# A token mixer's start-up: a wait in the queue of loads, a high part read from PSUM, and TensorE turning the identity

## The chip, the cores and the metric

The kernel runs on the 8 cores of one Trainium2 chip, cores 0 to 3 on one die and 4 to 7 on the other. Each core computes 8 of 64 sequences, with all weights loaded by itself; the cores exchange nothing. The metric is the device time of the slowest core, in microseconds (us). Engines: TensorE (PE) multiplies, ScalarE (ACT), VectorE (DVE) and GpSimd (POOL) do elementwise work, SyncE (SP) issues most loads.

## What is computed

The inputs are token numbers of 64 sequences of T = 128 tokens. The core of the reference:

```python
def _layer(x, W_in_l, cw, cb, WB, WC, Dv, Wo, g, b):
    x_in, x_gate = jnp.split(x @ W_in_l.T, 2, axis=-1)       # D = 256 -> 2 x INNER = 2 x 512
    xc = causal depthwise convolution of x_in (4 taps) + cb
    u = _silu(xc)
    h_t = 0.95 * h_(t-1) + 0.05 * (u @ WB.T)_t               # N = 64 states, scanned over the tokens
    y = (hs @ WC.T + Dv * u) * _silu(x_gate)
    z = y @ Wo.T + x
    return layer norm of z, times g, plus b

x = tok_emb[tokens] + pos_emb[:T]
for l in range(4):
    x = _layer(x, ...)
h = x + bucketed attention of norm(x)
h = h + a linear layer on fp8-rounded norm(h)
```

(The convolution, the recurrence and the last lines are put in words here.)

## The kernel before

A core works on its 8 sequences in groups of two (GT = 256 tokens, G = 4 groups). Activations of the layers lie with channels on the partitions: `x_res` holds the residual as two chunks of 128 channels. A step `i` is one group in one layer, 16 steps in all; `layer_body(i)` on each engine is its share of the steps i to i - 3, software-pipelined. All orders are written out by hand, one list for each engine, with semaphores between them. The attention and the last layer follow the 16 steps.

Products run in single-pass fp32 (float32r): each operand is split into a high part (a copy with fewer bits, made by ACT) and a low part (the rest, made by DVE or GpSimd), and three products are summed (high by high, high by low, low by high; `three`). Weights of every layer are loaded raw and split in the same way: `high_part(w, layer)` on ACT, `low_part(w, layer)` on DVE, where `w` is `x` (the first half of W_in), `g` (the gate's half), `b`, `c` or `o`.

The start-up, up to step 0 and 1:

- SP issues the loads in this order: token numbers, `x`, positions, parameters, `g`, `b`, `c` (two halves), then the attention's key rows and eight small copies of its planes (behind `zeroed`), `o`, then the weights of layer 1, each behind the low part of its forerunner in the same raw tile.
- GpSimd issues eight gathers of embedding rows (line 354), one for each sequence, 128 rows of 1 KB. Each signals its own `gathered[n]`.
- DVE makes the low part of `x`, then adds the positions to each gathered sequence (line 1158). After the second one it makes `xl[0]`, the low part of the first group's activations (line 1162), then come the other six additions, the low part of `g`, and the 12 convolution taps of step 0 (line 861).
- TensorE turns each sequence with the identity (line 1291, `embedded(g)`, two sequences to a bank `hc[g % 2]`), then runs step 0: 12 products for the first half of x (`x_half(0)`), 12 for the second, the turns of groups 1 to 3, then two halves of the gate's products, 24 in all, behind the gate's low part, then eight products for the attention's planes (line 1352).
- ACT makes the high part of `x`, copies the turned first group out of PSUM to `x_res` (line 546, `take_embedded(0)`), makes its high part `xh[0]` from `x_res` (line 511, `split_x(0)`), then the high parts of `g`, `b` and `c`; then step 0: a tap pair for each half (line 558), the copy of group 1 and its high part, the silu of each half (lines 576 and 577), the gates (line 568), and the planes' high parts (line 610).

`x_ready` counts groups that stand in `x_res`; `emb_turned` counts turned groups.

Of the kernel before, what the change touches and what calls it, by code (L numbers as in the profile page):

```python
# [19 lines left out]
ALU = mybir.AluOpType  # L20
ACT = mybir.ActivationFunctionType
F32 = mybir.dt.float32
# [13 lines left out]
def build(nc, t, out, dims):  # L36
    SEQS, T, D, INNER, N, LAYERS, HEADS, TABLES, BITS = dims
# [3 lines left out]
    TS = 2  # L41
# [14 lines left out]
    with ExitStack() as ctx:  # L56
# [16 lines left out]
        ident = sb("ident", [P, P])  # L73
# [14 lines left out]
        x_res = sb("x_res", [P, KC, SEQS * T])  # L88
        xh = [sb(f"xh{i}", [P, KC, GT], F32R) for i in range(XB)]
        xl = [sb(f"xl{i}", [P, KC, GT], F32R) for i in range(XB)]  # L90
# [65 lines left out]
        xin, gin, hc, z, turn = halves[0:2], halves[2:4], halves[4:6], halves[6], halves[7]  # L156
# [8 lines left out]
        gathered = [sem(f"gathered{j}") for j in range(SEQS)]  # L165
# [47 lines left out]
        def tokens(s):  # L213
            return slice(s % G * GT, s % G * GT + GT)
# [79 lines left out]
        with nc.Block() as block:  # L294

            @block.sync
            def _(sp):

                def load(w, layer):
                    if layer == LAYERS:  # L300
                        src = {"x": t["wq"], "g": t["wkv"], "c": t["wf"], "o": t["wo_attn"]}[w]
                        sp.dma_start(raw_of(w, layer), src).then_inc(raw_loaded[w], 16)
                    elif w == "c":

                        for half in range(2):
                            sp.dma_start(wc_raw[half * N:(half + 1) * N, :], t["wc"][layer]).then_inc(raw_loaded["c"], 16)
                    else:
                        src = {"x": t["win"][layer][:, :, 0:INNER], "g": t["win"][layer][:, :, INNER:2 * INNER],
                               "b": t["wb"][layer], "o": t["wo"][layer]}[w]
                        sp.dma_start(raw_of(w, layer), src).then_inc(raw_loaded[w], 16)  # L310

                sp.dma_start(idx[:], t["tokens"]).then_inc(idx_loaded, 16)
                load("x", 0)
                sp.dma_start(pos[:], t["pos_emb"][0:T, :]).then_inc(pos_loaded, 16)
                sp.dma_start(par[:], t["params"]).then_inc(par_loaded, 16)
                for w in "gbc":
                    load(w, 0)
                sp.wait_ge(zeroed, 2)
                sp.dma_start(wk_rows[:], t["wk_rows"]).then_inc(wk_loaded, 16)
                for j in range(P // HD):  # L320
                    sp.dma_start(planes[j * HD:(j + 1) * HD, j * W:(j + 1) * W], t["planes"]).then_inc(wk_loaded, 16)
                load("o", 0)
                for layer in range(1, LAYERS + 1):
                    for w in PIECES if layer < LAYERS else "xgco":

                        sp.wait_ge(w_low[w], layer)
                        load(w, layer)
                    if layer == 1:

                        for j in range(HQ * TABLES):  # L330
                            sp.dma_start(protos[j * BITS:(j + 1) * BITS, j * R:(j + 1) * R], t["protos"]).then_inc(blocks, 16)
                        for tile, src in ((gain, t["ln_g"]), (shift, t["ln_b"]), (bo, t["bo"]), (bias, t["bias"])):
                            sp.dma_start(tile[:], src.partition_broadcast(P)).then_inc(rows_loaded, 16)
                        for c, name in enumerate(("logit_temp", "input_scale", "weight_scale")):
                            sp.dma_start(scal[:, c:c + 1], t[name].partition_broadcast(P)).then_inc(scal_loaded, 16)
                for b in range(SEQS):
                    sp.wait_ge(res_in, b + 1)
                    sp.dma_start(out[b:b + 1, :, :].rearrange("b t d -> t (b d)"), res[b % 2]).then_inc(out_sent[b % 2], 16)
                for q in range(2):
                    sp.wait_ge(out_sent[q], 16 * (SEQS // 2))  # L340
# [152 lines left out]
            def _(act):  # L493
# [12 lines left out]
                def split_x(s):  # L506
                    if s >= XB:

                        act.wait_ge(gin_done, PAIRS * (s - XB + 1))
                    act.wait_ge(x_ready, s + 1)  # L510
                    nc.scalar.activation(xh[s % XB][:], x_res[:, :, tokens(s)], ACT.Copy).then_inc(x_high, 1)  # L511
# [17 lines left out]
                def weights_high(i):  # L529
                    for w, layer in chores(i):  # L530
# [9 lines left out]
                                act.wait_ge(z_done, (layer - 1) * G)  # L540
                        high_part(w, layer)

                def take_embedded(g):

                    act.wait_ge(emb_turned, g + 1)
                    nc.scalar.activation(x_res[:, :, tokens(g)], hc[g % 2], ACT.Copy).then_inc(x_ready, 1)
# [213 lines left out]
                        take_projection(projections[2])  # L760

                high_part("x", 0)
                take_embedded(0)
                split_x(0)
                high_part("g", 0)
                high_part("b", 0)
                high_part("c", 0)
# [18 lines left out]
            def _(dve):  # L786
# [6 lines left out]
                def low_part(w, layer):  # L793
                    dve.wait_ge(w_high[w], layer + 1)
                    raw, high = raw_of(w, layer), high_of(w, layer)
                    if w == "c" and layer < LAYERS:
                        raw, high = raw[N:2 * N], high[N:2 * N]
                    nc.vector.tensor_tensor(low_of(w, layer), raw, high.bitcast(F32), ALU.subtract).then_inc(w_low[w], 1)
# [356 lines left out]
                for j in range(SEQS):  # L1155
                    dve.wait_ge(gathered[j], 16)
                    dve.wait_ge(pos_loaded, 16)
                    nc.vector.tensor_tensor(emb[:, j, :], emb[:, j, :], pos[:], ALU.add).then_inc(pos_added, 1)
                    if j == 1:

                        dve.wait_ge(x_high, 1)
                        nc.vector.tensor_tensor(xl[0][:], x_res[:, :, tokens(0)], xh[0][:].bitcast(F32), ALU.subtract
                                                ).then_inc(x_low, 1)
                low_part("g", 0)
                dve.wait_ge(par_loaded, 16)
                for i in range(STEPS):
# [40 lines left out]
            def _(pe):  # L1207
# [76 lines left out]
                def embedded(g):  # L1284

                    if g >= 2:
                        pe.wait_ge(x_ready, g - 1)
                    for j in range(TS):
                        pe.wait_ge(pos_added, TS * g + j + 1)
                        for k in range(KC):  # L1290
                            last = nc.tensor.transpose(hc[g % 2][:, k, j * T:(j + 1) * T],
                                                       emb[:, TS * g + j, k * P:(k + 1) * P], ident[:])
                    last.then_inc(emb_turned, 1)
# [254 lines left out]
                        project(projections[2])  # L1548

                pe.wait_ge(consts_made, 4)  # L1550
                embedded(0)
                for i in range(STEPS):
                    layer_body(i)
# [67 lines left out]
```

## Time and profile before

| | us |
|---|---|
| median of 3 runs | 381.88 (381.76 to 382.09) |
| the profiled execution | 382.68 |
| longest span in it, core 5 | 380.9 |
| shortest span in it, core 7 | 377.9 |
| TensorE busy on core 5 | 333.5 |

The profile shows one execution. Its rows are of core 5, the slowest, if not said otherwise, with times from the start of the core's span. A chain of waits is followed back from the last instruction, at each step to what released it. The timeline gives each instruction's start and duration and, in brackets, how long its engine idled before it and what released it.

### The profile page before, as it was taken

What the parts mean: (1) busy time and instruction counts of PE and PEld (TensorE: products, weight loads), DVE (VectorE), ACT (ScalarE), POOL (GpSimd) and SP (SyncE); (2) the same over time, 40 slices, a digit from 0 to 9 for tenths busy, and PEclk for the clock granted to TensorE, in tenths of its full rate; (3) what the DMA queues carried; (4) which work ended last, traced back from release to release, by engine and by line L of the source; (5) the groups of instructions that cost most, each with busy time, mean ns of one, the idle gap of its engine ahead of it and who ended that gap; (6) DMA issues with size and microseconds to landing.
All of it is one profiled execution on the core that took longest, in us unless ns stands there. A gap on an engine that the chain in (4) does not pass through costs nothing.

```text
span 380.9 us, 8454 instructions; the slowest of 8 cores (377.9 to 380.9 us)
## 1 busy us (share of the span) xinstructions
PE 333.5 (88%) x2968; PEld 308.4 (81%) x2968; DVE 325.5 (85%) x755; ACT 273.6 (72%) x690; POOL 261.0 (69%) x233
## 2 busy tenths in 40 slices
PE   0489899999999999999994999999898979997782
PEld 0379799999999999999994997777777767875671
DVE  0488889999989999999997899699989998989764
ACT  2487977779878788887763554896868686967940
POOL 6433887688887798687796594956595757657521
PEclk9999899999999999999999798999999999999987
DMA  6933042110121111101000000000000000000000
GB/s 122 265 90 98 15 99 71 29 57 23 34 71 31 55 57 35 49 3 55 2 3 0 0 2 3 1 3 2 3 0 15 2 16 1 15 12 5 16 15 28
DMA packets 8474, 13.35 MB, mean 35 GB/s; under 512 B 2032, under 2 KB 4208, under 8 KB 8432
## 3 DMA queue, kind: packets, MB, share of 16 engines
q1 hardware_dynamic: 8048, 11.76, 11.1%
q0 software_dynamic: 384, 1.05, 1.0%
q8 instruction: 24, 0.39, 0.4%
q14 instruction: 18, 0.15, 0.1%
HBM read 11.75 MB, written 1.05 MB: 34 GB/s over the span
## 4 chain that ended last, share of the span: by engine, by line
PE 47%; DVE 34%; issue 6%; ACT 5%; POOL 5%; DMA 3%; DVEq 0%; POOLq 0%
PE bank L1218 25%; PE bank L1279 11%; DVE lmax L933 4%; DVE lsum L949 4%; PE bank L1234 4%; DVE nmx L960 3%; DVE u_all L941 2%; DVE gate_all L941 2%; ACT x_res L670 2%; POOL emb L354 2%; PE bank L1250 2%; PE bank L1252 2%; DMA emb<-in_tok_emb,idx 2%; DVE qv L997 2%; DVE nt L920 2%
## 5 line engine op out<-in xcount | busy, mean ns | idle before, releaser
L861 DVE SCALAR_TENSOR_TENSOR u_all<-bank,par,u_all 128x254 f32<-128x254 f32 (+2 forms) x192 | 77.0, 464 | 1.7 <-ACT u_all L558 1.5
L1218 PE MATMUL bank<-xh,win_h 128*128 128x256 f32 x256 | 54.4, 295 | 1.4 <-ACT xh L511 1.4
L1218 PE MATMUL bank<-xl,win_h 128*128 128x256 f32 x256 | 52.7, 288 | 0.0
L1218 PE MATMUL bank<-xh,win_l 128*128 128x256 f32 x256 | 52.7, 288 | 0.0
L670 ACT ACTIVATE x_res<-bank,nmx 128x128 f32<-128x128 f32 x128 | 45.8, 397 | 5.5 <-DVE nmx L960 5.4
L367 POOL TENSOR_TENSOR ul_all<-u_all,uh_all 128x512 fp32r<-128x512 f32 x32 | 41.4, 1295 | 8.2 <-ACT u_all L577 8.2
L373 POOL TENSOR_TENSOR yl<-u_all,yh 128x512 fp32r<-128x512 f32 x32 | 41.1, 1297 | 4.4 <-ACT yh L519 4.3
L1218 PEld LDWEIGHTS bank<-xh,win_h 128*128 128x128 f32 x256 | 41.2, 198 | 1.9 <-issue 1.8
L1218 PEld LDWEIGHTS bank<-xh,win_l 128*128 128x128 f32 x256 | 41.1, 197 | 0.0
L1218 PEld LDWEIGHTS bank<-xl,win_h 128*128 128x128 f32 x256 | 41.0, 197 | 0.0
L431 POOL TENSOR_TENSOR x_res<-x_res,srec 128x512 f32<-128x512 f32 x31 | 32.4, 1059 | 12.3 <-DVE srec L965 12.3
L1279 PE MATMUL bank<-wo_h,yh 128*128 128x256 f32 x128 | 36.4, 284 | 0.0
L1279 PE MATMUL bank<-wo_l,yh 128*128 128x256 f32 x128 | 36.2, 283 | 0.0
L1279 PE MATMUL bank<-wo_h,yl 128*128 128x256 f32 x128 | 36.2, 283 | 0.0
L361 POOL TENSOR_TENSOR xl<-x_res,xh 128x512 fp32r<-128x512 f32 x15 | 19.5, 1300 | 23.9 <-ACT xh L511 23.9
L558 ACT ACTIVATE u_all<-bank,par 128x256 f32<-128x256 f32 x64 | 32.7, 562 | 2.5 <-PE bank L1218 2.1
L519 ACT ACTIVATE yh<-u_all 128x512 fp32r<-128x512 f32 x32 | 20.0, 626 | 17.6 <-DVE u_all L811 17.6
L576 ACT ACTIVATE uh_all<-u_all 128x512 fp32r<-128x512 f32 x32 | 20.1, 627 | 14.5 <-DVE u_all L861 14.4
L670 ACT ACTIVATION_READ_ACCUMULATOR x_res<-bank,nmx 128x1 f32 x128 | 30.4, 237 | 0.0
L804 DVE SCALAR_TENSOR_TENSOR bank<-u_all,par,bank 128x256 f32<-128x256 f32 x64 | 29.0, 477 | 0.0
L448 POOL TENSOR_TENSOR u_all<-u_all,lrec 128x512 f32<-128x512 f32 x16 | 16.7, 1068 | 17.8 <-DVE lrec L955 17.8
L933 DVE TENSOR_REDUCE lmax<-bank 128x32 f32<-128x512 f32 x32 | 21.4, 678 | 5.1 <-PE bank L1218 5.1
(161 smaller groups left out, 1047.1 us busy)
## 6 DMA issues: line engine op xcount, KB each, us to landing
win_raw<-in_win SPq DMA_DIRECT2D x8, 512.0 KB, 5.7
wo_raw<-in_wo SPq DMA_DIRECT2D x4, 512.0 KB, 3.8
wc_raw<-in_wc SPq DMA_DIRECT2D x8, 128.0 KB, 2.8
out<-zn SPq DMA_DIRECT2D x8, 128.0 KB, 1.7
wb_raw<-in_wb SPq DMA_DIRECT2D x4, 128.0 KB, 4.9
protos<-in_protos SPq DMA_DIRECT2D x32, 0.2 KB
win_raw<-in_wq SPq DMA_DIRECT2D x1, 512.0 KB, 4.1
win_raw<-in_wkv SPq DMA_DIRECT2D x1, 512.0 KB, 4.3
```

Source lines behind the costliest of these rows:

```text
L367: nc.gpsimd.tensor_tensor(ul[s % 2][:, c], u[s % UB][:, c], uh[s % 2][:, c].bitcast(F32), ALU.subtract).then_inc(u_low, 1)
L373: nc.gpsimd.tensor_tensor(yl[:, c], u[s % UB][:, c], yh[:, c].bitcast(F32), ALU.subtract).then_inc(y_low, 1)
L431: nc.gpsimd.tensor_tensor(e2[:, j], e2[:, j], srec[:, j, :].unsqueeze(2).broadcast_to([P, HC, S]), ALU.mult).then_inc(share_in, 1)
L519: nc.scalar.activation(yh[:, c], u[s % UB][:, c], ACT.Copy).then_inc(y_high, 1)
L558: last = nc.scalar.activation(u[i % UB][:, m], xin[p][:, m % 2], ACT.Identity, bias=par[:, k_par, 16 + m:17 + m], scale=par[:, k_par, 4 * ...
L576: nc.scalar.activation(uh[i % 2][:, c], u[i % UB][:, c], ACT.Silu)
L670: last = nc.scalar.activation(e2[:, j, c, :], big[j][:, c * S:(c + 1) * S], ACT.Exp, bias=nmx[:, j, c:c + 1], accum_out=ssum[:, j, c:c + 1])
L804: nc.vector.scalar_tensor_tensor(hc[p][:, m % 2], u[s % UB][:, m], par[:, s // G, 20 + m:21 + m], hc[p][:, m % 2], ALU.mult, ALU.add).then ...
L861: nc.vector.scalar_tensor_tensor(dst[:, :, n:T], src[:, :, 0:T - n], par[:, k_par, 4 * m + 3 - n:4 * m + 4 - n], dst[:, :, n:T], ALU.mult, ...
L933: nc.vector.tensor_reduce(lmax[:, c, :], big[c][:].rearrange("p (a r) -> p a r", r=R), AX.X, ALU.max).then_inc(lmax_in, 1)
L1218: last = nc.tensor.matmul(outp, l(k), r(k), start=(n == 0), stop=(n == 3 * chunks - 1))
L1279: last = nc.tensor.matmul(z_of(s)[:, j, :], a[:, m, j * T:(j + 1) * T], w[b_][:, m, :], start=False, stop=(m == MC - 1 and n == 2), skip_g ...
```

## The change

Three edits, all in the start-up.

1. SP waits until the second gather has landed before it issues the load of `g`, and so all later loads.
2. ACT makes the first high part `xh[0]` straight from the bank that the turns filled (`embedded_high`), without the copy to `x_res`. DVE takes the low part from the same bank, and then copies the bank to `x_res` itself, which it signals with `x_ready`.
3. TensorE, once `x` has landed, turns the identity with itself 24 times into bank 7 (`turn`); nothing reads the results. Then it goes on as before.

```diff
                 sp.dma_start(par[:], t["params"]).then_inc(par_loaded, 16)
+                sp.wait_ge(gathered[TS - 1], 16)
                 for w in "gbc":
                     load(w, 0)
...
+                def embedded_high():
+
+                    act.wait_ge(emb_turned, 1)
+                    nc.scalar.activation(xh[0][:], hc[0], ACT.Copy).then_inc(x_high, 1)
...
                 high_part("x", 0)
-                take_embedded(0)
-                split_x(0)
+                embedded_high()
                 high_part("g", 0)
...
                     if j == 1:
                         dve.wait_ge(x_high, 1)
-                        nc.vector.tensor_tensor(xl[0][:], x_res[:, :, tokens(0)], xh[0][:].bitcast(F32), ALU.subtract
+                        nc.vector.tensor_tensor(xl[0][:], hc[0], xh[0][:].bitcast(F32), ALU.subtract
                                                 ).then_inc(x_low, 1)
+                        nc.vector.tensor_copy(x_res[:, :, tokens(0)], hc[0]).then_inc(x_ready, 1)
...
                 pe.wait_ge(consts_made, 4)
+                pe.wait_ge(raw_loaded["x"], 16)
+                for n in range(24):
+                    nc.tensor.transpose(turn[:, n // 2 % 2, n % 2 * T:(n % 2 + 1) * T], ident[:], ident[:])
                 embedded(0)
```

SP's queue at its start, of before (names with `in_` are tensors in memory; the third row is the load of `x`, the sixth that of `g`):

```order
L312 DMA idx<-in_tokens 128x8
L310 DMA win_raw<-in_win 128x2x512
L314 DMA pos<-in_pos_emb 128x256
L315 DMA par<-in_params 128x112
L310 DMA win_raw<-in_win 128x2x512
L310 DMA wb_raw<-in_wb 128x256
L306 DMA wc_raw<-in_wc 64x512 x2
L319 DMA wk_rows<-in_wk_rows 128x512 [waits zeroed]
```

and of the changed kernel:

```order
L312 DMA idx<-in_tokens 128x8
L310 DMA win_raw<-in_win 128x2x512
L314 DMA pos<-in_pos_emb 128x256
L315 DMA par<-in_params 128x112
L310 DMA win_raw<-in_win 128x2x512 [waits gathered1]
L310 DMA wb_raw<-in_wb 128x256
L306 DMA wc_raw<-in_wc 64x512 x2
L320 DMA wk_rows<-in_wk_rows 128x512 [waits zeroed]
```

No load has changed its place; the second `win_raw` has a wait, and all rows under it stand behind that.

TensorE's queue from its first instruction, of before:

```order
L1291 MATMUL bank<-ident,emb 128x128 [waits pos_added,consts_made]
L1291 MATMUL bank<-ident,emb 128x128
L1291 MATMUL bank<-ident,emb 128x128 [waits pos_added]
L1291 MATMUL bank<-ident,emb 128x128
L1218 MATMUL bank<-xh,win_h 128x256 [waits x_high,w_low_x]
```

and of the changed kernel:

```order
L1559 MATMUL bank<-ident 128x128 [waits raw_loaded_x,consts_made]
L1559 MATMUL bank<-ident 128x128 x23
L1297 MATMUL bank<-ident,emb 128x128 [waits pos_added]
L1297 MATMUL bank<-ident,emb 128x128
L1297 MATMUL bank<-ident,emb 128x128 [waits pos_added]
L1297 MATMUL bank<-ident,emb 128x128
L1224 MATMUL bank<-xh,win_h 128x256 [waits x_high,w_low_x]
```

The 24 turns stand ahead of the embedding's first turn, which itself stands ahead of the first product.

DVE's queue around the first low part, of before:

```order
L1158 TENSOR_TENSOR emb<-emb,pos 128x256 [waits pos_loaded,gathered1]
L1162 TENSOR_TENSOR xl<-x_res,xh 128x512 [waits x_high]
L1158 TENSOR_TENSOR emb<-emb,pos 128x256 [waits pos_loaded,gathered2]
L1158 TENSOR_TENSOR emb<-emb,pos 128x256 [waits pos_loaded,gathered3]
L1158 TENSOR_TENSOR emb<-emb,pos 128x256 [waits pos_loaded,gathered4]
```

and of the changed kernel:

```order
L1163 TENSOR_TENSOR emb<-emb,pos 128x256 [waits pos_loaded,gathered1]
L1167 TENSOR_TENSOR xl<-bank,xh 128x512 [waits x_high]
L1169 COPY x_res<-bank 128x2x256
L1163 TENSOR_TENSOR emb<-emb,pos 128x256 [waits pos_loaded,gathered2]
L1163 TENSOR_TENSOR emb<-emb,pos 128x256 [waits pos_loaded,gathered3]
L1163 TENSOR_TENSOR emb<-emb,pos 128x256 [waits pos_loaded,gathered4]
```

The copy to `x_res` has come in ahead of the six later additions, and the subtraction reads a bank instead of `x_res`.

## Rows read from the trace of the kernel before

**Rows 1.** Chain of waits, core 5, start to 50: start us, us, what.

```profile
13.37 7.35 DMA emb<-in_tok_emb,idx
...
39.38 1.28 POOL ul_all L367
...
40.70 1.11 PE bank L1234 x4
41.80 2.56 PE bank L1218 x12
```

**Rows 2.** Spans and mean granted TensorE clock of the cores.

```profile
core 1: 378.9 us, clock 0.976
...
core 5: 380.9 us, clock 0.970
```

**Rows 3.** Chain of waits of core 1, the same stretch.

```profile
40.28 0.74 PE bank L1234 x4
41.02 1.44 PE bank L1218 x12
42.45 0.44 PE bank L1267 x4
```

**Rows 4.** Busy time by window, core 5: window, length, engines (x instructions), PEclk, DMA share, GB/s.

```profile
40.00:44.00 4.00, 3.31 (x16) 3.31 (x16) 2.29 (x6) 3.98 (x9) 3.24 (x4) 0.61 0.01 1
```

**Rows 5.** Timeline of core 5, 0 to 40 us.

```profile
2.96 0.55 SPq L310 DMA_DIRECT2D win_raw<-in_win  x1
...
7.42 4.61 SPq L321 DMA_DIRECT2D planes<-in_planes  x8
...
8.76 1.06 ACT L504 ACTIVATE win_h<-win_raw 128x1024 fp32r<-128x1024 f32 x1 [6.75 <-DMA win_raw<-in_win]
...
13.45 0.42 DVE L1158 TENSOR_TENSOR emb<-emb,pos 128x256 f32<-128x256 f32 x1 [0.55 <-DMA emb<-in_tok_emb,idx]
...
14.66 0.60 ACT L546 ACTIVATE x_res<-bank 128x512 f32<-128x512 f32 x1 [4.85 <-PE bank L1291]
...
15.83 1.04 ACT L504 ACTIVATE win_h<-win_raw 128x1024 fp32r<-128x1024 f32 x1
...
16.06 0.77 PE L1218 MATMUL bank<-xh,win_h 128*128 128x256 f32 x2 [1.44 <-ACT xh L511]
...
16.56 1.43 DVE L1158 TENSOR_TENSOR emb<-emb,pos 128x256 f32<-128x256 f32 x4
...
17.60 0.61 ACT L502 ACTIVATE wc_h<-wc_raw 128x512 fp32r<-128x512 f32 x1
...
21.11 1.02 ACT L558 ACTIVATE u_all<-bank,par 128x256 f32<-128x256 f32 x2 [1.02 <-PE bank L1218]
...
22.22 4.73 DVE L861 SCALAR_TENSOR_TENSOR u_all<-bank,par,u_all 128x254 f32<-128x254 f32 x12
...
26.93 1.97 PE L1352 MATMUL bank<-planes,wk_rows 128*128 128x256 f32 x8 [0.74 <-ACT x_res L546]
26.99 0.63 ACT L576 ACTIVATE uh_all<-u_all 128x512 fp32r<-128x512 f32 x1 [0.20 <-DVE u_all L861]
...
29.63 1.29 DVE L894 TENSOR_TENSOR wp_l<-bank,wp_h 128x512 fp32r<-128x512 f32 x2 [1.46 <-ACT wp_h L610]
```

**Rows 6.** DMA view of core 5, 4 to 24 us, in 40 slices.

```profile
GB/s 102 127 180 131 192 120 108 216 286 369 375 402 397 309 281 259 292 292 271 312 178 304 240 246 213 234 184 168 156 324 332 270 53 0 0 0 0 0 0 8
...
planes<-in_planes SPq DMA_DIRECT2D x8, 2.0 KB, 5.5
```

**Rows 7.** Line 310, W_in loads issued at 22.3 and, below, at 12.5.

```profile
DMA to landing us min/median/max: 5.1/5.1/5.1
...
DMA to landing us min/median/max: 8.3/8.3/8.3
```

**Rows 8.** Chain of waits of core 2, around 43 us, at the lower clock.

```profile
43.63 0.85 PE bank L1267 x4
```

**Rows 9.** Line 354, the eight gathers of core 5.

```profile
DMA to landing us min/median/max: 6.7/7.2/8.7
```

## The prediction

> **What bounds the kernel now.** I read the chain of waits first. From 40.70 us on it runs on the tensor engine (TensorE, PE) [rows 1]; before that point it is a chain of first arrivals: the last of eight gathers lands 7.35 us after its issue at 13.37, and VectorE (DVE) then makes the gate weights' low part at 21.09. So the reader should see two regimes: a start-up of 40.7 us, and a steady part that only shifts when the start-up gets shorter. The change touches the start-up alone.
>
> To turn a shift into a time I compared cores. Core 5 leaves its start-up at 40.70 and has a span of 380.9, that is 340.2 behind the marker. Core 1 leaves at 40.28 with a span of 378.9, that is 338.6 behind [rows 1 to 3]. The 1.5 us between them are the clock: core 5 needs 2.56 us for the 12 products at 41.80 (213 ns each), core 1 needs 1.44 (120 ns) [rows 1, 3], and core 5's granted clock reads 0.61 from 40 to 44 us, a stretch that TensorE enters idle [rows 4]. This fall to the lower of the two levels (1.2 against 2.4 GHz) costs whoever gets it 1.5 us, and the slowest core has it. The profiled execution took 382.68, which is 1.8 above its longest span; the median of the three runs is 381.88, 0.8 below that execution. I sum against the profiled one and carry the difference over to the median.
>
> Within the start-up of core 5 three paths run side by side. **The tensor path**: second gather in, added at 13.45, turned, copied by ACT at 14.66, split, 24 products from 16.06 until they release ACT's second pair of taps at 21.11. **The weights' path on ACT**: the gate's, B's and C's high parts from 15.83 to 18.21, ahead of the first taps. **The gather path on DVE**: the last addition, the gate's low part, 12 taps from 22.22 to 26.95 [rows 5]. The ends meet at ACT's second silu: it starts at 26.99 and has waited 0.20 for DVE, so ACT by itself would have been there at 26.79. A gain needs both.
>
> **The change, part by part.**
>
> *The wait on SyncE (SP).* The gate's load was issued at 2.96, B's and C's right behind it [rows 5]. Now SP waits until the second gather has landed, and everything queued behind shifts: those four loads, the key rows, eight small plane loads, layer 0's output weights and layer 1's input weights. When does the second gather land? Before it did at about 13.4. What has to arrive for it is now x 0.52 MB, pos 0.13, par 0.06 and two gathers of 0.13 each, 0.97 MB. The rates of the DMA view, in steps of 0.5 us, add up to 0.73 MB by 8.5 us and to 0.97 MB at about 9.3; by 12.5 they had moved 2.1 MB, so 1.1 MB of other things had gone ahead or beside [rows 6]. So it is 9.3 at the earliest, and 13.4 if the gathers do not profit. I take 10.3, nearer to the first, as the byte count is nearer to what is left in the queues.
>
> The gate's weights then start at 10.3. A load of this size took 5.1 us with little beside it and 8.3 us behind another and among gathers [rows 7]. I take 5.1: the queue is empty and nothing is ahead, so it lands at 15.4. B and C add 0.39 MB; at the 250 to 300 GB/s of this stretch [rows 6] that is 1.3 to 1.6 us, so C is there at about 16.8, when ACT comes to it. ACT needs 2.4 us from the start of the gate's high part to the end of C's (15.83 to 18.21 before), so it runs from 15.4 to 17.8. The first taps start at 17.8 and the second pair at 18.8, against 21.11: **2.3 us sooner**. With the bounds: 9.3 gives 3.3 sooner, 13.4 gives 0.8 later at 5.1 us a load and 4.0 later at 8.3.
>
> *The high part straight from PSUM.* One ACT pass of 0.60 us (the copy at 14.66) leaves the tensor path. DVE subtracts from PSUM now, at 0.65 us for 512 elements (two in 1.29 at 29.63). It also takes over the copy to the residual, for which ACT took 0.60; I count 0.65 more on DVE, ahead of the other six additions [rows 5]. On the tensor path this is 0.6 saved; on the gather path the 0.65 is spent in time in which DVE used to wait for gathers.
>
> *The 24 turns of the identity.* They start when x has landed, 8.7 us on core 5. A turn at the lower level takes 0.85/4 = 0.21 us [rows 8], at the upper one 0.44/4 = 0.11 [rows 3], so 24 take 2.6 to 5.1. TensorE's first 24 products took 5.0 us against 2.9 at 120 ns, so they ran at the lower level nearly to their end. By this nearest row I take 4.7, until 13.4, and the upper level for what follows. They stand **ahead** of the embedding's turns in TensorE's queue, and the second addition could be ready at 10.8; so 2.6 us of this is spent on waiting. The embedding's turns then take 0.7, ACT's high part 0.6, and the products start at 14.9 and are through at 17.8, 24 by 0.12. Before, 21.07. So the tensor path gets 3.3 us shorter, and 1.0 of this is slack, as the weights' path sets 18.8.
>
> *The gather path.* The low part of x waits for the high part (14.75), takes 0.7, the copy 0.65, six additions at 0.36 (four in 1.43) 2.15: 18.3. The last gather is issued at 13.4 and took 7.35; it must land by 17.9 not to count. Layer 1's weights, half a megabyte, are gone from the stretch, 1.7 us at 300 GB/s, and so are most of the small loads; I take 18.0. The gate's low part takes 1.2, and 12 taps 4.73: they end at 24.2 against 26.95, 2.7 sooner; ACT wants them at 26.79 - 2.3 = 24.5. With 0.3 to spare this path does not decide, but it caps the gain at 2.7.
>
> The Trainium skill bears on the first wait. In "DMA: Bandwidth & Descriptors", section "Queues, rings and completion order", it says that each DMA engine alternates between the queues it has work for, a packet at a time. By that rule a backlog on SP's queue would hardly hold up the gathers' queue, and the second gather would stay at 13.4 or near it; the trace shows gathers taking 6.7 to 8.7 us beside a filled queue [rows 9], and none beside an empty one.
>
> *What is late next.* The planes used to be issued from 7.42 to 12.0 [rows 5] and took 5.5 us [rows 6]; shifted by 10.3 - 3.0 = 7.3 us the last is issued at 18.9 and in by 24.3. TensorE wants them for the products of line 1352, at 26.93 before, 24.6 now: covered by 0.3, and if the shift is 1 us longer it costs what is over. Layer 0's output weights come behind them, and ACT takes those after the results of L1352. TensorE, now early, waits for ACT's copy of the second embedding with some 2 us of idling; if its clock falls there, the 24 gate products take 1.5 us more, of which 0.74 is covered by TensorE's wait ahead of L1352 [rows 5]; the other 0.8 at most would reach ACT. I count nothing for it, as ACT has its second silu and two gates to do in that time, and keep the 0.8 for the range.
>
> **The sum.** 2.3 us off the marker of core 5; all behind shifts with it, the 1.5 us of the lower clock included, since one of eight cores will have it again. 382.68 - 2.3 = 380.4 for the profiled execution, 381.88 - 2.3 = **379.6** for the median.
>
> **The rivals.**
>
> 1. *The turns do not lift the clock.* Then 24 by 0.213 = 5.1, until 13.8; the embedding's turns 0.9, the high part 0.6 and the start 0.1 bring the products to 15.5, and they take the old 5.0: 20.5 against 21.11. The gain is 0.6 to 0.7, so **381.2**. For it: the turns at 13 to 14.6 us left the first products slow; but they were four. Beside it stands the Trainium skill, "TensorE: Matmul & The Clock Gate", section "Part 4: PE-mode transpose", by which the clock gate does not open for transposes as it does for products; no row here separates them.
>
> 2. *Slower: the gathers share the engines fairly and gain nothing.* The second one stays at 13.4. The gate's load takes 5.1 to 6 beside the last gathers and lands at 18.5 to 19.4, ACT is through with C at 21.3 to 21.9, the second taps start at 22.3 to 22.9, 1.2 to 1.8 later than 21.11: **383.4**. It decides from a landing at 12.6 on (12.6 + 5.1 + 2.4 + 1.0 = 21.1). For it: all eight gathers took 6.7 to 8.7 us, the late ones hardly less than the early ones [rows 9]. Against it: the byte count above.
>
> 3. *In between.* A landing at 11.3 to 12.5 gives 1.3 to 0.1 sooner: **380.6 to 381.8**.
>
> 4. *The clock falls on no slow core.* The marker's idle time moves by 2 us, and core 1 was spared before: 1.5 less, **378.1**.
>
> **How the numbers follow.** The forecast, with landings of 9.3 to 11.3 and 378.6 to 380.6, gets 0.55; rival 1 gets 0.15, rival 2 0.14, rival 3 0.11, rival 4 0.05. Within 0.2% is within 0.76 us, about what a measurement of this kernel can tell from no change. Rival 1 lies on its edge and is halved, as is rival 3: faster 0.55 + 0.05 + 0.07 + 0.05, some 0.70; same 0.16; slower 0.14. The range leaves out most of rivals 2 and 4: 378.4 to 382.1.
>
> **What the profile of after would show.** The second gather added near 10.8 on core 5 (rival 2: near 13.4). The 24 turns switch from 213 to 110 ns before they end, and the products behind run at 120 (rival 1: 213). ACT's gate high part at 15.4, waiting for its load, the first taps at 17.8, the marker at 38.4. The forecast would be wrong if the loads behind the wait take over 7 us, or if a queue that I called covered, the planes above all, holds TensorE at L1352.

## The result: slower by about 0.5%, where 0.6% faster was forecast

The changed kernel, called after from here on, takes 383.90 us (median of 15 runs), the kernel before on the same chip 382.13. The ratio is 1.0046, with a 95% interval from 1.0031 to 1.0061. Forecast were 379.6 and a range up to 382.1; the time lies above both. In some executions the cores of one die run at a lower clock and take longer; the medians given here include them, the ratios and the means over cores leave them out.

The profiled execution of after took 383.9. Its cores, in the view of the spans:

```profile
core 0: 378.3 us, clock 0.976
core 1: 377.3 us, clock 0.970
core 2: 382.1 us, clock 0.966
core 3: 376.7 us, clock 0.971
core 4: 382.0 us, clock 0.966
core 5: 381.8 us, clock 0.971
```

This is the first thing to see: the cores have fallen into two groups. Cores 1 and 3 are about 2 us faster than before [rows 2: 378.9 for core 1], cores 2, 4 and 5 are 1 us slower than the slowest of before, 380.9 on core 5 in its profiled execution. The mean of the eight spans over all runs is 379.5 us in both kernels (for the kernel before it comes from the 63 runs measured beside the experiments, on other chips); what grew is the distance from the fastest core to the slowest, from 2.3 us to 4.9 us in a run. Which core is last changes from run to run: each one's average lies between 379.1 and 380.2. So the change did not make the average core slower. It made the cores unequal, and the time is that of the last one.

The chain of waits of core 2 (start us, us, what), after:

```profile
4.10 4.04 DMA emb<-in_tok_emb,idx
...
9.95 9.20 DMA wc_raw<-in_wc
...
20.33 1.81 ACT u_all L564 x4
...
22.67 1.12 PE bank L1297 x4
23.79 4.88 PE bank L1224 x24
...
41.63 0.74 PE bank L1240 x4
42.37 1.43 PE bank L1224 x12
```

The second gather is in at 8.14, far sooner than the 13.4 of before. But the load of C's weights, which SyncE issues behind its wait, takes 9.20 us, and ScalarE (ACT) can begin its taps only at 20.33. The chain then does what the chain of before did not do [rows 1]: from 22.67 on it runs through 24 gate products of TensorE, which take 4.88 us. The marker, the first products of L1240 behind GpSimd's low part, comes at 41.63, later than the 40.70 of core 5 before. The fall of the clock behind the marker, 2.56 us for 12 products in [rows 1], is absent on this core.

The timeline of core 2, after (start us, us, engine and line, operation, idle time before it):

```profile
7.04 4.82 PE L1559 MATMUL bank<-ident 128*128 128x128 f32 x24 [7.04 <-DMA win_raw<-in_win]
8.16 0.55 SPq L310 DMA_DIRECT2D win_raw<-in_win  x1
...
12.32 0.60 ACT L547 ACTIVATE xh<-bank 128x512 fp32r<-128x512 f32 x1 [4.34 <-PE bank L1297]
13.07 0.47 PE L1224 MATMUL bank<-xh,win_h 128*128 128x256 f32 x2 [0.78 <-ACT xh L547]
13.38 0.40 PE L1224 MATMUL bank<-xh,win_l 128*128 128x256 f32 x2
13.56 0.68 DVE L1169 COPY x_res<-bank 128x512 f32<-128x512 f32 x1
...
17.16 1.06 ACT L505 ACTIVATE win_h<-win_raw 128x1024 fp32r<-128x1024 f32 x1 [4.24 <-DMA win_raw<-in_win]
...
19.18 0.63 ACT L502 ACTIVATE wc_hl<-wc_raw 64x512 fp32r<-64x512 f32 x1 [0.65 <-DMA wc_raw<-in_wc]
20.23 1.90 ACT L564 ACTIVATE u_all<-bank,par 128x256 f32<-128x256 f32 x4
20.29 0.42 DVE L1163 TENSOR_TENSOR emb<-emb,pos 128x256 f32<-128x256 f32 x1 [0.49 <-DMA emb<-in_tok_emb,idx]
...
21.77 4.74 DVE L866 SCALAR_TENSOR_TENSOR u_all<-bank,par,u_all 128x254 f32<-128x254 f32 x12
...
24.01 0.63 PE L1224 MATMUL bank<-xh,win_l 128*128 128x256 f32 x2
28.70 0.60 ACT L574 ACTIVATE gate_all<-bank 128x512 f32<-128x512 f32 x1 [0.47 <-PE bank L1224]
```

The tensor path was shortened as meant: the first products start at 13.07 and take 120 ns each (0.40 for a row of two). By 16.4 they are all done, almost 4 us before ACT takes what they made, because ACT stands 4.24 us in front of the gate's weights. That load was issued at 8.16 and landed at 17.16, 9.0 us for half a megabyte.

The gather path is late as well. The last gather of core 2 is added at 20.29, and VectorE's (DVE's) taps, which begin at 21.77, end at 26.5, just ahead of ACT's second silu at 26.60; on core 4 that silu even waits 0.20 for them. Over the cores the last gather lands between 18.1 and 20.4 us (mean 19.3), before it was 17.0 to 20.7 (mean 18.8). So only the first gathers gained, not the last.

The same timeline on core 1, where the gate's load was in at 13.67:

```profile
13.67 1.06 ACT L505 ACTIVATE win_h<-win_raw 128x1024 fp32r<-128x1024 f32 x1 [1.68 <-DMA win_raw<-in_win]
...
17.08 1.91 ACT L564 ACTIVATE u_all<-bank,par 128x256 f32<-128x256 f32 x4
...
19.67 4.74 DVE L866 SCALAR_TENSOR_TENSOR u_all<-bank,par,u_all 128x254 f32<-128x254 f32 x12
```

Over the eight cores the gate's high part starts at 16.1, 13.7, 17.2, 13.9, 17.1, 17.0, 15.8 and 13.9 us. On cores 1, 3 and 7 it is early, and these are cores whose marker (38.1 to 38.6) beats all of before; there VectorE's taps, from 19.67 on core 1, decide instead (on core 3 ACT's next step at 22.06 waits 0.62 for them). On 2, 4 and 5 it is late and the marker stands at 41.2 to 42.2.

What the wait does to the transfers stands in the rates of the DMA view (4 to 24 us, steps of 0.5). Core 2 before, then after:

```profile
GB/s 270 184 201 208 208 202 219 261 176 170 180 184 240 215 318 246 279 268 285 232 311 294 299 340 353 295 324 344 320 127 184 70 0 0 0 29 106 176 352 295
```

```profile
GB/s 242 178 244 239 308 358 218 180 107 148 8 41 8 86 106 258 234 133 139 117 164 174 246 297 299 266 268 204 167 148 116 209 344 401 348 377 291 70 131 217
```

From 8 to 11 us core 2 moved 0.58 MB before and 0.20 MB after. The load behind the hole doesn't catch up: 106 to 258 GB/s from 11 to 15 us, where 215 to 318 had flowed before. Adding up the same rows of all eight cores gives 0.8 to 1.1 TB/s in the hole from 9 to 11 us, against 1.9 to 2.2 before, and 0.45 MB a core less moved between 4 and 13 us (1.71 against 2.16).

### The profile page after: what moved, and what is told of

Same layout as the page of the kernel before. It is cut to its first block, busy times and chain, and to the rows that moved or that the text cites. A ratio compares the mean times of both kernels' runs of the same rounds, so it can differ in the third digit from the quotient of the medians.

```text
span 382.1 us, 8502 instructions; the slowest of 8 cores (376.7 to 382.1 us)
## 1 busy us (share of the span) xinstructions
PE 337.2 (88%) x2992; PEld 312.5 (82%) x2992; DVE 327.6 (86%) x756; ACT 272.4 (71%) x689; POOL 259.9 (68%) x233
## 4 chain that ended last, share of the span: by engine, by line
PE 48%; DVE 34%; ACT 5%; issue 5%; DMA 4%; POOL 4%; SPq 0%; DVEq 0%; POOLq 0%; ACTq 0%
PE bank L1224 25%; PE bank L1285 11%; DVE lmax L938 4%; DVE lsum L954 4%; PE bank L1240 3%; DVE nmx L965 3%; DMA wc_raw<-in_wc 2%; DVE u_all L946 2%; DVE gate_all L946 2%; ACT x_res L676 2%; DVE nt L925 2%; PE bank L1256 2%; PE bank L1258 2%; PE bank L1273 2%; PE bank L1340 1%
## 5 line engine op out<-in xcount | busy, mean ns | idle before, releaser
L432 POOL TENSOR_TENSOR x_res<-x_res,srec 128x512 f32<-128x512 f32 x31 | 32.4, 1059 | 13.4 <-DVE srec L970 13.4
L520 ACT ACTIVATE yh<-u_all 128x512 fp32r<-128x512 f32 x32 | 20.0, 626 | 16.8 <-DVE u_all L816 16.8
L449 POOL TENSOR_TENSOR u_all<-u_all,lrec 128x512 f32<-128x512 f32 x16 | 16.8, 1068 | 18.8 <-DVE lrec L960 18.8
L449 POOL TENSOR_TENSOR gate_all<-gate_all,lrec 128x512 f32<-128x512 f32 x16 | 16.8, 1072 | 11.7 <-DVE lrec L960 11.7
```

Of the source, the lines that this page charges most:

```text
L432: nc.gpsimd.tensor_tensor(e2[:, j], e2[:, j], srec[:, j, :].unsqueeze(2).broadcast_to([P, HC, S]), ALU.mult).then_inc(share_in, 1)
L449: nc.gpsimd.tensor_tensor(ev, ev, rv, ALU.mult).then_inc(p_in, 1)
L520: nc.scalar.activation(yh[:, c], u[s % UB][:, c], ACT.Copy).then_inc(y_high, 1)
```

## Experiments

My theory after the result: the wait on SyncE stops a stream of loads that all cores need at their full rate; turns and the high part from PSUM are good, but come to nothing without it. Rivals: the gathers, now first, take the engines from the gate's load; and the turns or the read from PSUM cost something themselves.

**e1: after without the wait.**

```diff
                 sp.dma_start(par[:], t["params"]).then_inc(par_loaded, 16)
-                sp.wait_ge(gathered[TS - 1], 16)
```

> The changed kernel without SyncE's wait; the high part from PSUM and the 24 turns stay. Theory A (the wait is the loss: the gate's, B's and C's loads, issued at about 8 us, take 6 to 9 us beside the other six gathers, differently on each core, and hold ScalarE): the loads are in before ScalarE comes to them, the gate's high part starts right behind the first high part, and the kernel is faster than before by 0.5 to 1.5 us, 380.7 to 381.6, with spans as close together as before. Theory B (the turns are the loss: they hold the embedding's turns up, and TensorE's later idling lets its clock fall): still 383 to 384.

It took 383.02 us, ratio 1.0010 (1.0000 to 1.0019). The distance between the cores is 3.1 us. So the wait costs some 0.36% of the time, the difference of the two ratios, but the rest of the change alone brings nothing either, where theory A had 380.7 to 381.6. Chain and timeline of core 5, the slowest in e1's profile, whose execution (384.22 us) was itself the slowest of e1's:

```profile
12.00 8.82 DMA emb<-in_tok_emb,idx
```

```profile
18.40 1.02 ACT L563 ACTIVATE u_all<-bank,par 128x256 f32<-128x256 f32 x2 [0.28 <-PE bank L1223]
...
20.73 1.26 POOL L361 TENSOR_TENSOR xl<-x_res,xh 128x512 fp32r<-128x512 f32 x1 [7.78 <-ACT xh L511]
20.85 1.42 DVE L1162 TENSOR_TENSOR emb<-emb,pos 128x256 f32<-128x256 f32 x1 [2.70 <-DMA emb<-in_tok_emb,idx]
...
23.32 4.73 DVE L865 SCALAR_TENSOR_TENSOR u_all<-bank,par,u_all 128x254 f32<-128x254 f32 x12
```

ACT's second taps start at 18.40, 2.7 us sooner than the 21.11 of core 5 in [rows 5]. VectorE waits for the last gather, and its taps start at 23.32, 1.1 later than before. The gather itself is not what is later: it landed at 20.82, and at 20.72 on core 5 before. The other microsecond is the addition behind it, which took 1.42 here, beside a pass of GpSimd (POOL) that the earlier ACT had released, and 0.42 before:

```profile
20.74 0.42 DVE L1158 TENSOR_TENSOR emb<-emb,pos 128x256 f32<-128x256 f32 x1 [1.32 <-DMA emb<-in_tok_emb,idx]
```

No run separates the two passes, so that one slowed the other is not shown. On six of the eight cores ACT's second silu now waits for VectorE, where it did on three before. The gather path has swallowed the gain.

**e2: before with the wait alone.**

```diff
                 sp.dma_start(par[:], t["params"]).then_inc(par_loaded, 16)
+                sp.wait_ge(gathered[TS - 1], 16)
```

> The kernel before plus SyncE's wait alone. Theory A: slower than before, 383 to 385, with ScalarE idle ahead of the gate's high part on the slow cores and spans 4 to 6 us apart. Theory B: as before or faster, 380 to 382, since nothing delays TensorE.

384.62 us, ratio 1.0048 (1.0030 to 1.0066), cores 5.1 us apart. The wait alone loses as much as the whole change. One row of core 2's chain:

```profile
10.12 9.70 DMA wc_raw<-in_wc
```

**e3: after without the turns.**

```diff
-                pe.wait_ge(raw_loaded["x"], 16)
-                for n in range(24):
-                    nc.tensor.transpose(turn[:, n // 2 % 2, n % 2 * T:(n % 2 + 1) * T], ident[:], ident[:])
```

> The changed kernel without the 24 turns. Theory A: on slow cores the loads decide, not the first products, so the time stays at 383 to 384.5; the first 24 products run at the lower level and end at about the same time, as they start about 1.5 us sooner. Theory B: 381 to 382.

385.27 us, ratio 1.0055 (1.0034 to 1.0077), above the 384.5 of theory A. Timeline of core 5 in e3:

```profile
13.46 0.63 PE L1224 MATMUL bank<-xh,win_l 128*128 128x256 f32 x2
```

Without the turns the first products take 213 ns (0.63 for a row of two), with them 120 ns on all eight cores of after. The turns do lift the clock; against after the difference in the whole is inside the intervals. ACT waits for weights in either.

**e4: who makes the gate's load slow?** In after, the gathers from the third on wait until C's weights have landed, so that nothing runs beside the load except B's and C's.

```diff
+                    if n == TS:
+                        pool.wait_ge(raw_loaded["c"], 32)
```

> The changed kernel with GpSimd's gathers three to eight held back until C's weights have landed, one look. If the gathers are what makes the loads behind the wait slow (theory A's cause), the gate's load takes 4 to 5 us and lands at 12.5 to 13.5 on every core. If it is something else (the loads of all cores restarting at once, or memory itself), it still takes 6 to 9 us on some cores. The total is longer, by 2 to 4 us, as the last gather comes later.

One execution, 391.58 us, as the gathers are late. The gate's load, issued at 9.3 to 10.0, still took 4.7 to 6.8 us (mean 6.0), against 6.2 to 9.0 (mean 7.3) in after. The rates of core 0, and its load:

```profile
GB/s 70 193 147 135 194 174 202 211 355 197 0 0 0 0 8 102 147 172 168 143 143 152 268 338 227 169 124 115 176 110 411 414 209 147 205 53 49 127 160 201
```

```profile
DMA to landing us min/median/max: 6.6/6.6/6.6
```

The load was issued at 9.49. Nothing moves until about 11, and then, up to 15, 102 to 172 GB/s, with no gather beside it. So the second half of the expectation holds. By these two executions the gathers account for some 1.3 us of the mean load, an estimate; the empty start and a low rate stay without them. Why one core gets 4.7 us and another 6.8 in the same execution, this run doesn't tell.

**e5: after with 32 more turns in TensorE's idle time**, ahead of the last sequence's embedding.

```diff
+                            if g == G - 1:
+                                for n in range(32):
+                                    nc.tensor.transpose(turn[:, n // 2 % 2, n % 2 * T:(n % 2 + 1) * T], ident[:], ident[:])
```

> The changed kernel plus 32 further turns of the identity in TensorE's idle time behind the turns of the third group, so that the clock stays at the upper level for the gate's 24 products. Theory A1 (on slow cores the loss has a second half: TensorE idles, its clock falls, the gate's products at 213 ns and the key products behind them stand on the chain and hold ScalarE): the products run at 120 ns, and the time falls by 1 to 1.5 us against the changed kernel, to 382.0 to 383.3. Theory A2 (the late loads alone decide, the slow products are covered): no change, 383.5 to 384.5.

383.14 us against 382.24, ratio 1.0033 (1.0018 to 1.0048). The intervals don't tell it from after, but the part that it is about can be read off the traces. First core 2 of after in the view of stretches (us; PE, PEld, DVE, ACT and POOL busy; granted clock, DMA share, GB/s), then core 3 of e5, whose weights were 1.1 us later still, in the timeline:

```profile
20.00:24.00 4.00, 1.33 (x6) 1.33 (x7) 3.71 (x8) 3.95 (x8) 0.57 (x1) 0.67 0.77 272
24.00:28.00 4.00, 4.00 (x20) 4.00 (x20) 3.97 (x9) 3.99 (x8) 2.16 (x3) 0.50 0.25 91
```

```profile
18.24 1.06 ACT L505 ACTIVATE win_h<-win_raw 128x1024 fp32r<-128x1024 f32 x1 [3.28 <-DMA win_raw<-in_win]
19.10 3.66 PE L1334 MATMUL bank<-ident 128*128 128x128 f32 x32
21.33 1.90 ACT L564 ACTIVATE u_all<-bank,par 128x256 f32<-128x256 f32 x4
24.50 0.40 PE L1224 MATMUL bank<-xh,win_l 128*128 128x256 f32 x2
28.75 1.08 ACT L574 ACTIVATE gate_all<-bank 128x512 f32<-128x512 f32 x2
```

In after TensorE has nothing but one pair of turns from 17 to 22.67, its clock reads 0.50 behind that, the lower of its two levels, and a pair of gate products takes 0.63. In e5 it takes 0.40, and ACT doesn't wait for the gate. From the first taps to the marker it is 21.4 to 21.6 us on cores 2, 4 and 5 of after and 20.1 on cores 3, 4 and 7 of e5. So the clock's fall in this idle time cost the slow cores 1.3 us of their start-up. That the whole time falls by as much isn't shown.

**e6: hold back only what nobody needs soon.** The wait is moved: SyncE issues the gate's, B's and C's loads, the key rows and the planes at once, and waits for the last gather ahead of the next megabyte, layer 0's output weights and layer 1's.

```diff
-                sp.wait_ge(gathered[TS - 1], 16)
                 for w in "gbc":
                     load(w, 0)
...
+                sp.wait_ge(gathered[SEQS - 1], 16)
                 load("o", 0)
```

> The changed kernel with its wait moved: the gate's, B's, C's, key and plane loads go out at once, and SyncE waits for the last gather only ahead of layer 0's output weights (and layer 1's behind them), one megabyte that nobody wants before 29 us. Theory: with no wait the gathers are late because of this megabyte; without it the last gather lands at 17 to 19 instead of 20 to 22, the gate's low part comes sooner, and the kernel gains 1.5 to 2.5 us on before, 380.2 to 381.2. Rival: the gathers are bound by their own queue and by memory, not by this megabyte: last landing unchanged, time as without a wait, 382.5 to 383.1.

381.18 us against 382.24: ratio 0.9954 (0.9939 to 0.9970), 0.5% faster. The mean core is 2.0 us below that of the kernel before in the same comparison (377.2 and 379.3). The last gather, which landed between 17.0 and 20.7 before, lands between 16.9 and 17.9. Two cores lag, 4 and 5, as the timeline of core 4 shows:

```profile
7.38 4.44 PE L1559 MATMUL bank<-ident 128*128 128x128 f32 x24 [7.38 <-DMA win_raw<-in_win]
14.10 0.67 PE L1297 MATMUL bank<-ident,emb 128*128 128x128 f32 x2 [1.52 <-DVE emb L1163]
...
16.11 0.63 PE L1224 MATMUL bank<-xh,win_l 128*128 128x256 f32 x2
```

The 24 turns were over at 11.8, but the second gather could be added only at 13.6. But for the first tile's turns TensorE idled in between, and its clock had fallen back by the time of the products: 213 ns each, where the six other cores have 120. The markers of these two are at 40.25 and 39.61, those of the six others at 37.4 to 38.3.

**e7: before with the moved wait alone.**

```diff
+                sp.wait_ge(gathered[SEQS - 1], 16)
                 load("o", 0)
```

> The kernel before with the same moved wait and nothing else: SyncE waits for the last gather ahead of layer 0's output weights. If the tensor path (16.1 to 21.1 us) then decides, it gains only 0.2 to 0.8 us on before; the last gather lands as in the run above. If the output weights come too late for ScalarE, slower by up to 1 us.

381.92 us, ratio 0.9996 (0.9986 to 1.0007). The last gather lands as early as in e6 (16.4 to 18.1), and ACT's second silu waits for VectorE on no core. The tensor path, with its products at 213 ns, decides. Neither path is worth anything alone.

**e8: before with the 24 turns alone** (the three lines of e3, put into before).

> The kernel before plus the 24 turns alone. If the turns lift the clock, the first products run at 120 ns and end 1 to 2 us sooner, but the gather path keeps the end: within 0.2% of before, as the run without a wait was. If they hold the embedding's turns up on cores where x lands late, up to 0.5 us slower.

382.77 us, ratio 1.0008 (0.9995 to 1.0020). As in e1, ACT's second silu waits for VectorE on six cores.

**e9: e6 without turns.** The diff is that of e3.

> The kernel with the moved wait (last gather ahead of layer 0's output weights) and the high part from PSUM, without the 24 turns. Theory: once the loads are right the tensor path decides and its first 24 products run at the lower level, so the turns are worth 1 to 2 us: 381.3 to 382, about as the moved wait alone, less up to 0.6 for the copy that leaves the path. Rival: the turns are worth nothing even then, 380.2 to 381.

381.10 us against 382.45, ratio 0.9961 (0.9948 to 0.9974). The mean core gains 1.1 us on that of the kernel before (378.65 against 379.73), where e6 gains 2.0. Yet the intervals don't tell the two ratios apart: the cores lie only 1.7 us apart, and 3.3 in e6. Again the last core decides, and not the average. Against e7, which has neither the turns nor the high part from PSUM, e9 is faster beyond the intervals. So with the gathers freed the high part from PSUM is worth something even without the turns; why it is more than the 0.6 us of the pass that it saves was not followed.

**e10: e6 with more turns**, so that TensorE doesn't idle: 8 after the first tile's own turns, and 6 after the second's, before the products.

```diff
+                        if g == 0 and j == 0:
+                            for n in range(8):
+                                nc.tensor.transpose(turn[:, n // 2 % 2, n % 2 * T:(n % 2 + 1) * T], ident[:], ident[:])
...
                 embedded(0)
+                for n in range(6):
+                    nc.tensor.transpose(turn[:, n // 2 % 2, n % 2 * T:(n % 2 + 1) * T], ident[:], ident[:])
```

> The moved wait, the high part from PSUM, the 24 turns, and 8 more behind the first sequence's turns and 6 behind the second's, so that TensorE does not idle between its warming and its first products. Theory: the two cores that fell back to the lower level there keep the upper one; markers within 1.5 us of each other, 0.3 to 1.5 us faster than with 24 turns: 379.2 to 380.5. Rival: the extra turns delay the embedding's turns by 0.9 where both gathers land together, and no gain is left: 380.5 to 381.5.

380.17 us, ratio 0.9933 (0.9920 to 0.9947), the lowest of all; its interval is just clear of that of e9 and overlaps that of e6. Timeline of core 5 in e10, TensorE:

```profile
7.05 4.30 PE L1562 MATMUL bank<-ident 128*128 128x128 f32 x24 [7.05 <-DMA win_raw<-in_win]
...
12.47 1.04 PE L1301 MATMUL bank<-ident 128*128 128x128 f32 x8
14.12 0.44 PE L1297 MATMUL bank<-ident,emb 128*128 128x128 f32 x2 [0.62 <-DVE emb L1163]
14.39 0.82 PE L1565 MATMUL bank<-ident 128*128 128x128 f32 x6
...
15.65 0.40 PE L1224 MATMUL bank<-xh,win_l 128*128 128x256 f32 x2
```

Here it idled 0.62 us ahead of the second embedding instead of 1.52, and the products run at 120 ns. The length of this idle isn't all: core 0 of e10 idled 1.71 us there, between the 8 turns and the second embedding, and its products take 120 ns too. Seven of eight markers are at 37.5 to 38.8. The eighth, core 1 with 39.8, had its second gather so late that TensorE idled 2.6 us; its first products took 213 ns, and with 378.9 us it is the slowest core again.

**e11: the moved wait further forward**, ahead of the key rows and planes.

```diff
                 for w in "gbc":
                     load(w, 0)
+                sp.wait_ge(gathered[SEQS - 1], 16)
                 sp.wait_ge(zeroed, 2)
```

> As the moved wait with PSUM and 24 turns, but the wait for the last gather stands ahead of the key rows and planes, so that they too are issued behind it. If bytes ahead of the gathers are what matters, the last gather is sooner by another 0.5 to 1 us; but the planes, issued at 17 to 22, land at 23 to 26, when TensorE wants them at 24: 380 to 382, and slower than the run with the wait behind them if the planes hold TensorE.

381.49 us, ratio 0.9957 (0.9945 to 0.9970), that of e6. The last gather does land sooner, at 15.1 to 16.8, but in e6 the gather path had already ceased to decide, so nothing comes of it. For the time key rows and planes may run beside the gathers or not; holding back the megabyte behind them is enough.

## Why the prediction was wrong

**What held.** The steady part shifts with the start-up: core 3 runs 338.6 us behind its marker, as core 1 did before. The second gather does come sooner with nothing behind it, at 7.4 to 9.6 us; on six cores that is ahead of the 9.3 that I had called the earliest. The Trainium skill, "DMA: Bandwidth & Descriptors", section "Queues, rings and completion order", has a DMA engine alternate between its queues a packet at a time. From that I had worked out a second gather near 13.4; the trace disagrees with this conclusion, 8.14 on core 2, and no run here tests the alternation itself. Rival 2 falls for the second gather, though not for the last. The turns took 4.3 to 5.4 us (4.7 forecast) and gave products of 120 ns, so rival 1 falls, and e3 and e9 show its other side, 213 ns without them. The Trainium skill's section "Part 4: PE-mode transpose" in "TensorE: Matmul & The Clock Gate" speaks for rival 1; here the measurement decides otherwise: on core 2 the turns themselves go from 213 to 110 ns at the twentieth. VectorE's copy took 0.68 (0.65 forecast), and TensorE's products of L1358 waited for no plane.

**The step that failed** is the choice between two rows, 5.1 and 8.3 us: "I take 5.1: the queue is empty and nothing is ahead". It took 6.2 to 9.0 us, on core 2 longer than the upper row. The queue of one core was empty; but its load started from nothing, beside six gathers, and got 106 to 258 GB/s. e4 puts some 1.3 us of this on the gathers. A nearer row, which the prediction doesn't show, was the gate's own load in the kernel before, issued at 2.96 on core 5:

```profile
DMA to landing us min/median/max: 8.7/8.7/8.7
```

The sum with the measured terms for core 2: 8.2 + 9.0 = 17.2 for the gate's load, 3.1 for ACT up to the taps (2.4 forecast; 0.65 is a wait for C), 20.2. Forecast was 17.8, so 2.4 us of late weights against a gain of 2.3: ACT's second pair of taps starts at 21.1, where it did before.

**The second step that failed** is "if its clock falls there ... I count nothing for it, as ACT has its second silu and two gates to do in that time". It fell on seven cores of eight, the early ones 1 and 3 too, and furthest on 2, 4 and 5, where nearly all of the 24 products ran at 213 ns. From the second taps to the marker core 2 needs 20.5 us, core 5 needed 19.6 before, and on core 3 of e5 it is 19.2. So it cost 0.9 against before and 1.3 against e5, more than the 0.8 that I had kept as a bound. That bound was mis-sized itself: 24 products at 213 instead of 120 ns are 2.2 us more by the prediction's own rows, not 1.5, and from the first to the last they took 5.2 us on core 2 and 3.1 on core 5 before. Late weights lengthened TensorE's idle time, but cores 1 and 3 show that it didn't need them.

**The third step that failed** is the last gather, "I take 18.0". It landed at 18.1 to 20.4. The weights of layer 1 were gone from the stretch, but it came no sooner than before. The taps were to end at 24.2 and ended at 26.5 on core 2 (24.4 on core 1). So on the slow cores the gather path, which was to cap the gain at 2.7 us, would have left some 0.5 us of it even with the weights in time. That is an argument from the trace of after; e1, where the weights are in time and the gathers late, gains nothing.

**What I didn't price** is that eight cores draw the landing of this load anew in each execution. I summed one core, with one value for each term. The load spreads by 3.5 us between cores, and a wait at the head of the path turns the spread into markers from 38.1 to 42.2, where they were from 39.1 to 41.0. On cores 1 and 3 the marker came at 38.1, near the 38.4 of the forecast, but the time is not theirs. Rival 4 came in part: only core 7 has the fall of the clock behind its marker. Core 2 lost as much further on: it runs 340.5 us behind its marker, core 3 338.6. The view of stretches, core 2 and then core 3, shows one place of it in the granted clock:

```profile
340.00:360.00 20.00, 16.85 (x218) 13.59 (x216) 17.19 (x39) 16.35 (x64) 12.03 (x13) 0.91 0.04 14
...
340.00:360.00 20.00, 16.01 (x213) 12.91 (x212) 17.05 (x42) 17.27 (x76) 13.61 (x14) 1.00 0.03 9
```

The two stretches don't hold quite the same work, as core 2 is 3.5 us behind at the marker. What makes the clock fall there, and how much of the 1.9 us between the cores it explains, wasn't tested.

The outcome is close to the figure of rival 2 (383.4), but by luck: its mechanism had the second gather stay at 13.4, and it came at 8.14, while the weights and the last gather were late. The sentence of the prediction that named it was the last one, on loads behind the wait taking over 7 us; it should have been a rival with a chance of its own, as its row, 8.3 us, was on the table.

The gain itself was real: e6 and e10 lower the mean core by 2.0 and 2.4 us, about the 2.3 of the forecast, with the loads in another order. Freeing the gathers of the next megabyte is needed (e1 and e8 without: nothing) but brings nothing alone (e7). With the high part from PSUM added it brings 0.4% (e9), with 24 turns on top 0.5% (e6), with 38 turns 0.7% (e10). And the weights must not be stopped (after: slower).

**What stays open.** Why the rate behind the hole is low and different on each core isn't settled. That all cores share one limit fits the sums of the rates (about 2 TB/s in the kernel before from 6 to 17 us, up to 2.6 in e6), but I ran nothing on fewer cores to show it.

## What to carry to other kernels

A wait in a load queue stops all that is behind it, and this start-up, bound by loading, didn't get the stopped time back: put the wait ahead of the first load that nobody needs soon. Where all cores must finish, write down each landing as a spread over the cores and sum the path of the last one. And where two paths end within half a microsecond of each other, test both edits together before calling either worthless; turns that lift the clock must also reach up to the work they are for.

## What the runs showed of the chip beyond that

- Turning an identity lifts TensorE's clock: 24 turns of 128 columns, and the products behind take 120 ns, on all eight cores of after. Idle time behind the turns can undo it, at once or later: with 1.52 us of it ahead of the second embedding the first products of core 4 of e6 took 213 ns, with 1.86 us those of core 5 of e11 began at 120 ns and fell to 213 on the way.
- The clock column doesn't show the level at the first work. Core 5 of e3, whose products take 213 ns from 14 to 18 us, reads 1.00 there:

```profile
14.00:18.00 4.00, 4.00 (x21) 4.00 (x21) 1.41 (x5) 0.00 (x0) 0.00 (x0) 1.00 0.99 145
```

  Go by the duration of a product there, and not by the column.
- After an empty stretch a load's first bytes come late: issued at 9.49, first counted near 11 (core 0 of e4).
- A gather of 128 rows took 4.0 us on core 2 of after with nothing behind it on SyncE's queue, and 6.7 to 8.7 us beside a full one [rows 9].
